# A language-model tower on one core: order of the first loads, rows of ones on ScalarE, and a return in four transfers

## The diff under test

The ids and types of group 0 are fetched first; then come the embedding constants, the relative tables and the weights. Their transfers count on four semaphores, and each engine waits for the one it needs where it needs it. The two type rows land in `mrows` instead of `rows`, and VectorE prepares position and type rows before the tables. The rows of ones in `ks` are written by ScalarE instead of GpSimd. `orel` is read back in four transfers of 32 partitions.

```diff
-        N_CONST = 16 * (6 + 5 + 2 + 2 + 1)
-        N_SETUP_G = 7
+        N_CONST = 16 * (6 + 4)
+        N_SETUP_G = 5
...
         @block.sync
         def _(sp):
-            def load(dst, src):
-                sp.dma_start(dst, src).then_inc(const_in, 16)
+            def load(dst, src, landed=const_in):
+                sp.dma_start(dst, src).then_inc(landed, 16)
...
-            for dst, src in ((w_q, wq), (w_k, wk), (w_v, wv), (w_r, wr_t), (w_fk, wk_t), (w_fv, wv_t)):
-                load(dst[:, :].rearrange("p (c n) -> p c n", c=CT), src.rearrange("(c p) n -> p c n", p=P))
-            load(pos0[:, :], pos)
+            fetch(0)
+            load(pos0[:, :], pos, embed_in)
+            load(mrows[:, 0:D], bass.AP(typ.tensor, 0, [[0, P], [1, D]]), embed_in)
+            load(mrows[:, D:2 * D], bass.AP(typ.tensor, D, [[0, P], [1, D]]), embed_in)
+            load(ekf[:, R - 1:3 * R], ek, tables_in)
+            load(eqf[:, R - 1:3 * R], eq, tables_in)
             load(gam[:, :], bass.AP(gamma.tensor, 0, [[0, P], [1, D]]))
             load(bet[:, :], bass.AP(beta.tensor, 0, [[0, P], [1, D]]))
+            for dst, src in ((w_k, wk), (w_q, wq), (w_v, wv), (w_r, wr_t), (w_fk, wk_t), (w_fv, wv_t)):
+                load(dst[:, :].rearrange("p (c n) -> p c n", c=CT), src.rearrange("(c p) n -> p c n", p=P))
             load(mur[:, :], mu_r)
             load(muk[:, :], mu_k)
-
-            load(rows[:, 0:D], bass.AP(typ.tensor, 0, [[0, P], [1, D]]))
-            load(rows[:, D:2 * D], bass.AP(typ.tensor, D, [[0, P], [1, D]]))
-
-            load(ekf[:, R - 1:3 * R], ek)
-            load(eqf[:, R - 1:3 * R], eq)
...
-            load(avt[:, :], bass.AP(ev_wide, 0, [[HD, P], [1, S * HD]]))
+            load(avt[:, :], bass.AP(ev_wide, 0, [[HD, P], [1, S * HD]]), avt_in)
...
-                    sp.dma_start(orel[:, :], bass.AP(o_dram.tensor, 0, [[32 * HB, 4], [P * HB, 32], [1, HD * HB]]))\
-                      .then_inc(orel_in, 16)
+                    for j in range(4):
+                        sp.dma_start(orel[32 * j:32 * (j + 1), :],
+                                     bass.AP(o_dram.tensor, 32 * j * HB, [[P * HB, 32], [1, HD * HB]]))\
+                          .then_inc(orel_in, 16)
...
         @block.gpsimd
-            pool.wait_ge(setup_g, 5)
-            for i in range(2):
-                gps.memset(ks[i][KR:KR1, :], 1.0).then_inc(setup_g, 1)
             pool.wait_ge(setup_g, N_SETUP_G)
-            pool.wait_ge(const_in, N_CONST)
-            pool.wait_ge(setup_v, N_SETUP_V)
...
         @block.scalar
             act.wait_ge(setup_g, N_SETUP_G)
+            for i in range(2):
+                nc.scalar.activation(ks[i][KR:KR1, :], vx[KR:KR1, 0:1].broadcast_to([NPART, HB * S]), ACT.Copy)\
+                    .then_inc(ones_in, 1)
+            act.wait_ge(const_in, N_CONST)
...
         @block.vector
-            dve.wait_ge(const_in, N_CONST)
+            dve.wait_ge(embed_in, 16 * 3)
+            link(vec.tensor_tensor(pos0[:, :], pos0[:, :], mrows[:, 0:D], ALU.add))
+            link(vec.tensor_tensor(dtype_[:, :], mrows[:, D:2 * D], mrows[:, 0:D], ALU.subtract))
+            dve.wait_ge(tables_in, 16 * 2)
...
-            link(vec.tensor_tensor(pos0[:, :], pos0[:, :], rows[:, 0:D], ALU.add))
-            link(vec.tensor_tensor(dtype_[:, :], rows[:, D:2 * D], rows[:, 0:D], ALU.subtract))
+            dve.wait_ge(const_in, N_CONST)
...
         @block.tensor
-            pe.wait_ge(const_in, N_CONST)
-            pe.wait_ge(setup_v, 4 + 3)
+            pe.wait_ge(setup_v, 2 + 4 + 3)
```

More of the change, by code:

```diff
@@ L214, in tower_kernel @@
         const_in = sem("const_in")
+        embed_in = sem("embed_in")
+        tables_in = sem("tables_in")
+        avt_in = sem("avt_in")
+        ones_in = sem("ones_in")
         setup_v = sem("setup_v")
@@ L402, in weigh_rel_out @@
                 if c == 0 and past(g):
-                    sp.wait_ge(orel_in, 16 * g)
+                    sp.wait_ge(orel_in, 64 * g)
                     apart(sp)
@@ L423, in store @@
                 sp.dma_start(out[g], h2[:, :].rearrange("p (b n) -> p b n", b=GB)).then_inc(stored, 16)
-            run(dict(fetch=fetch, q_third=q_third, k_third=k_third, weigh_rel_out=weigh_rel_out, store=store))
+            run(dict(fetch=lambda g: past(g) and fetch(g), q_third=q_third, k_third=k_third, weigh_rel_out=weigh_rel_out, store=store))
             sp.wait_ge(stored, 16 * NG)
@@ L467, in position @@
                 pool.wait_ge(words_in, 16 * GB * (g + 1))
+                if not past(g):
+                    pool.wait_ge(setup_v, 2)
                 gps.tensor_tensor(rows3, rows3, pos0[:, :].unsqueeze(1).broadcast_to([P, GB, D]), ALU.add)\
@@ L472, in gamma_ @@
                 pool.wait_ge(normed[0], GB * (g + 1))
+                if not past(g):
+                    pool.wait_ge(const_in, N_CONST)
                 if past(g, 3):
@@ L768, in combine @@
                 vec.reciprocal(rden[:, :], ot3[:, :, HD]).then_inc(rden_ready, 1)
-                dve.wait_ge(orel_in, 16 * (g + 1))
+                dve.wait_ge(orel_in, 64 * (g + 1))
                 vec.tensor_tensor(h2[:, :].rearrange("p (b h d) -> p b h d", b=GB, d=HD), ot4[:, :, :, 0:HD],
@@ L867, in k @@
             def k(g, e):
+                if not past(g):
+                    pe.wait_ge(const_in, N_CONST)
                 for bank, n in left("turn1", g, range(CT)):
@@ L880, in relq @@
                         pe.wait_ge(slots_in, 16 * (2 * SLOTS + NPART))
+                        pe.wait_ge(ones_in, 2)
                     pe.wait_ge(k_in, 16 * SLOTS * (g + 1))
@@ L950, in weigh_rel @@
             def weigh_rel(g, c):
+                if not past(g):
+                    pe.wait_ge(avt_in, 16)
                 bank, n = place("weigh_rel", g, c)
```

## What the kernel has to compute

```python
h = layernorm(word_emb[ids] + pos + type_emb[types]) * gamma + beta
# attention on x = layernorm(h); rel[l, m] = clip(l - m, -64, 64) + 64
logits = (q @ k.T + einsum('bhld,lmd->bhlm', q, Ek[rel])
          + einsum('bhmd,lmd->bhlm', k, Eq[rel])
          + einsum('lmd,lmd->lm', Eq[rel], Ek[rel])) * scale
attn = softmax(logits)
out = attn @ v + einsum('bhlm,lmd->bhld', attn, Ev[rel])
h = h + out
# feed-forward on x = layernorm(h), x_prev = x moved by one token
xr = mu_r * x + (1 - mu_r) * x_prev;  xk = mu_k * x + (1 - mu_k) * x_prev
h = h + sigmoid(xr @ W_r) * (square(relu(xk @ W_k)) @ W_v)
```

## Where the time went without the edit

| | |
|---|---|
| time, median of 3 (lowest to highest) | 2386.12 us (2383.64 to 2388.38) |
| profiled execution: time, span | 2390.26 us, 2388.4 us |
| busy: TensorE, VectorE, ScalarE, GpSimd | 90%, 69%, 59%, 48% |
| chain that ended last, by engine | TensorE 48%, VectorE 13%, DMA 13%, GpSimd 11%, issue 7%, SyncE's queue 4% |
| chain, some lines | landing of `tyt<-in_types` 8%, gather L462 6%, `o_dram<-xrk` 5%, SyncE's queue L408 3% |
| mean granted TensorE clock | 0.963 of full speed |

### Profiler output for the unedited kernel

The page is one execution under the profiler, slowest core; times in us unless marked ns, Lnnn a source line. Parts: engine busy times, 40 slices in busy tenths (PEclk is TensorE's granted clock), DMA queues, the critical chain, the costliest instruction groups (busy, mean ns, idle before and its releaser), DMA issues.

```text
span 2388.4 us, 74078 instructions
## 1 busy us (share of the span) xinstructions
PE 2143.7 (90%) x29954; PEld 1745.3 (73%) x29954; DVE 1644.1 (69%) x6587; ACT 1416.3 (59%) x2401; POOL 1148.0 (48%) x971
## 2 busy tenths in 40 slices
PE   0599999999999999999999999999999999999994
PEld 0477777787777777777777777778777777877873
DVE  2467777676777667767767777766777776777662
ACT  0366665566666566666566666656666656666661
POOL 4355555444655444554544455544455444445330
PEclk9799999999999999999999999999999999999997
DMA  2355454344454344445334545434444533444411
GB/s 66 89 117 116 98 123 103 90 102 116 102 117 118 83 102 110 108 106 124 88 92 110 117 101 121 112 91 100 108 111 106 125 86 92 110 116 99 116 37 45
DMA packets 243071, 243.22 MB, mean 102 GB/s; under 512 B 154363, under 2 KB 222123, under 8 KB 230315
## 3 DMA queue, kind: packets, MB, share of 16 engines
q1 hardware_dynamic: 236586, 221.70, 40.0%
q0 software_dynamic: 6144, 16.79, 2.6%
HBM read 137.66 MB, written 100.68 MB: 100 GB/s over the span
## 4 chain that ended last, share of the span: by engine, by line
PE 48%; DVE 13%; DMA 13%; POOL 11%; issue 7%; SPq 4%; ACT 1%; POOLq 0%; DVEq 0%; ACTq 0%
PE ps L829 16%; PE ps L848 11%; DMA tyt<-in_types 8%; PE ps L841 7%; POOL rows L462 6%; PE ps L937 5%; PE ps L913 5%; DMA o_dram<-xrk 5%; POOL h L493 3%; SPq L408 3%; DVE rq L750 3%; DVE bn L665 2%; PE ps L899 2%; DVE rows L674 2%; POOL rstd L451 1%
## 5 line engine op out<-in xcount | busy, mean ns | idle before, releaser
L488 POOL TENSOR_TENSOR rq<-rq,mx 128x512 f32<-128x512 f32 x512 | 552.3, 1094 | 726.5 <-DVE mx L750 722.0
L913 PE MATMUL ps<-ks,qs 96*128 96x128 bf16 x2048 | 506.0, 283 | 87.7 <-DVE mx L750 87.7
L750 DVE CUSTOM_DVE_ANT_0 rq<-ps,rq 128x128 f32<-128x128 f32 x2048 | 464.2, 284 | 93.8 <-PE ps L829 92.6
L505 ACT ACTIVATE rk<-ps 128x512 f32<-128x512 f32 x832 | 482.6, 632 | 61.5 <-PE ps L899 31.2
L829 PE MATMUL ps<-ident,rk 128*128 128x128 f32 x2048 | 514.2, 301 | 0.0
L829 PEld LDWEIGHTS ps<-ident,rk 128*128 128x128 f32 x2048 | 306.0, 149 | 53.0 <-issue 19.6
L913 PEld LDWEIGHTS ps<-ks,qs 96*128 96x128 bf16 x2048 | 241.1, 118 | 124.9 <-DVE mx L750 95.0
L829 PE MATMUL ps<-ident,rq 128*128 128x128 f32 x2048 | 322.3, 285 | 1.2 <-ACT rk L505 1.0
L562 ACT ACTIVATE rq<-rq 128x1024 f32<-128x1024 f32 x256 | 270.3, 1056 | 78.6 <-POOL rq L488 78.6
L829 PEld LDWEIGHTS ps<-ident,rq 128*128 128x128 f32 x2048 | 257.7, 149 | 50.4 <-issue 41.7
L505 ACT ACTIVATE parts<-ps 128x512 bf16<-128x512 f32 x256 | 148.5, 593 | 241.6 <-DVE ps L707 124.6
(11 more groups left out here) (82 smaller groups left out, 3790.5 us busy)
## 6 DMA issues: line engine op xcount, KB each, us to landing
o_dram<-xrk SPq DMA_DIRECT2D x128, 256.0 KB, 4.8
k_dram<-parts SPq DMA_DIRECT2D x64, 384.0 KB, 2.8
ks<-k_dram SPq DMA_DIRECT2D x64, 384.0 KB, 5.7
q_dram<-parts SPq DMA_DIRECT2D x64, 384.0 KB, 6.8
qs<-q_dram SPq DMA_DIRECT2D x64, 384.0 KB, 5.2
ks<-k_dram SPq DMA_DIRECT2D x64, 256.0 KB, 7.2
qs<-q_dram SPq DMA_DIRECT2D x64, 256.0 KB, 6.5
orel<-o_dram SPq DMA_DIRECT2D x32, 512.0 KB
```

What stands on the lines that cost most here:

```text
L488: gps.tensor_tensor(part, part, mx[:, GB * u:GB * (u + 1)].unsqueeze(2).broadcast_to([P, GB, S]), ALU.subtract).then_inc(centred, 1)
L505: return nc.scalar.activation(dst, src, ACT.Copy)
L750: ins = vec.tensor_tensor_reduce(out=rq3[:, n, :], in0=ps[bank][:, b * S:(b + 1) * S], in1=rq3[:, n, :], scale=1.0, scalar=LOWEST, op0=ALU ...
L913: mm(dst, qs4[g % 2][0:KR, u, :, b], ks4[g % 2][0:KR, u, :, b], start=True, stop=False)
```

## On the chip

The kernel now needs 3.1% less time.

| | before | after |
|---|---|---|
| time, median of 6 (lowest to highest) | 2385.65 us (2379.13 to 2389.14) | 2311.59 us (2310.78 to 2314.69) |
| ratio, 95% interval | | 0.9692 (0.9682 to 0.9703) |
| span of the profiled execution | 2388.4 us | 2309.6 us |
| span's start to the issue of the first return of relative values | 167.59 us | 133.42 us |
| from there to the issue of the last return (31 groups) | 2176.34 us | 2138.24 us |

By stage the gain of the two profiled executions is 34.2, 38.1 and 6.5 us, 78.8 together (the medians differ by 74.1).

A forecast was written before the change was run, and what follows sets the result against it. The prediction took TensorE to set the middle and a serial wait for group 0's words to set the start. Gains of 35 us at the start, 4.5 at the end and 8 in the middle, together 47, gave 2339 us, range 2320 to 2352.

The forecast's parts named there:

- The start: Kernel start: fetching group 0's ids first moves type step from 49.7 to about 15.5, table load leaves path; 35 us gained.
- the end: Kernel end: the return of relative values in four transfers takes about 4.5 us instead of 9.01; 4.5 us gained.
- the term of the middle: Middle groups: earlier landing of ids could free 30 us of GpSimd waits; against issue time and TensorE's hiding, 8 us counted.
- The feared side: Slower case, chance 0.02: four transfers no quicker, ids delayed 1.5 us in 31 groups, contention at the start; about 2397 us.

## Review

### Why the prediction was wrong

The kernel became 74 us faster (2385.65 to 2311.59 us); 47 us had been forecast, to 2339 us with a range down to 2320. The start and the end came out near their terms; the term of the middle was far too small, 8 us where 38.1 were measured.

**The start was right.** The forecast said that group 0's words wait behind the setup, and that fetching the ids first and taking the table load off the path gains 35 us. The first return of relative values is issued at 133.42 us instead of 167.59: 34.2 us. Three kernels with this start and another return, or another place of the fetch, issued it at 130.56 to 131.86, so the figure is good to some 3 us. The type step came at 17.36 us, not 15.5: from the first gather to words with positions the forecast allowed 11 us, and it took 12.8 (3.79 to 16.57). Up to 0.8 more came from VectorE, whose last cast took 2.32 us instead of 0.28 beside GpSimd's position add and ended at 16.72, with three small steps behind it. Moving the rows of ones to ScalarE is part of this: with them back on GpSimd, ahead of the first gather, the kernel took 2320.64 us, 9.1 more.

**The end was about right.** The forecast read the 9.01 us return as few DMA engines sharing the work and expected 4.5 us. Four transfers take 3.89 us from first issue to VectorE's start, 5.1 us less than the 9.03 of one, and the DMA share during the return rises from 0.21 to 0.58. The rest of the end adds 1.4 us. That smaller transfers alone do not make it quicker was shown by two transfers of 64 partitions with an outermost dimension of 2: the share fell to 0.13, the return took 14.1 us and the kernel 2508.75. The shares speak for the number of engines, as the forecast read it. The Trainium skill states the rule in "DMA: Bandwidth & Descriptors", section "Why a DMA increments its semaphore by 16 and not by 1": a transfer issued by SyncE uses the largest number of engines up to 16 that divides the slowest dimension of both access patterns, and the lowest-numbered ones. Dimensions of 4, 2 and 32 give 4, 2 and 16 engines by it, and the two halves of the two-transfer kernel the same 2. The shares agree for 4 (0.24 with one return) and 2 (0.13); for 16 the 0.58 shows only that more than 9 engines' worth was at work.

**The middle is the step that failed.** The forecast saw that GpSimd waits 30 us in all for ids and types queued behind the return, but then set 1.5 us more issue time per group against it, said without a row that TensorE hides part of it, and counted 8 us. It gave nothing for a faster return in the middle and nothing for the clock. The middle gained 38.1 us. With the return in one transfer again the kernel took 2353.80 us and its 31 middle groups 2176.12 us, as before the change: the four transfers are the main cause of the measured outcome, worth 42 us of the 74, and the new start the rest. Two things had been missed:

- Hardly anything hid the wait. With one return and the ids fetched ahead of it, GpSimd's wait for types (29.3 us with one return alone) was gone and the middle was 28.0 us shorter. GpSimd's list has the residual right behind the gathers, VectorE's list has the statistics of that residual ahead of the next logits, and TensorE has only three logit banks. So with the change 29.7 us less wait on GpSimd became 31.4 less on VectorE and 31.6 less on TensorE at the logits (24.9 less over all its waits). The page before said it: the landing of the types was 8% of the chain that ended last, 191 us, or some 22 landings of 8.5 us in 31 groups. A wait that the chain passes through in most groups is paid in most groups.
- TensorE's clock came on top. In a group before the change it fell to 0.50 (1.2 GHz) behind an idle 3.12 us; in the same group after, behind 1.7 us, it stayed at 1.00. Over the 31 groups the same matmuls took 13.2 us less busy time, at a granted clock of 0.98 instead of 0.97. That, with 24.9 us less idle, is the 38.1. Busy time of this stretch went with the mean clock of the execution elsewhere too: 2048.36 us at 0.965 with one return, 2036.11 at 0.973 with the change, 2032.46 at 0.977 with the ones back on GpSimd. But that last stretch was no shorter (2137.93 us), so the 13.2 is a part of the sum and not shown to be worth as much alone.

With one return but the ids fetched ahead of it the kernel took 2323.14 us and the middle 2148.14: the queueing of the ids is 28 us of the middle's 38. The cause of the other 10 stays open. VectorE then met the return late in 25 places, 17.8 us in all, as it did in only 2 (1.1 us) while the ids were late too; but fetching the ids first also made the return leave 1.2 us later in a group, and the slow return was not tried without that.

**The feared side did not come.** SyncE needs longer to issue four transfers: the fetch of ids came 1.85 us after the first return issue, instead of 0.70 (medians of 29 groups), 1.15 more where the forecast had feared 1.5. But the types landed 2.0 us after their issue instead of 8.5, and no gather waited for them, so the delay did not show.

### What to carry to other kernels

Look at the outermost dimension of every large transfer and compare its DMA share with 16 engines: a share of a quarter, as here, points to few engines, and a small transfer issued behind it on the same queue can pay for it (8.5 us to the landing of the types instead of 2.0). When the chain that ended last passes through such a landing in most groups, count its idle time in full, follow it through the in-order lists of the engines behind it, and look whether TensorE's clock falls after the waits. When one limit is lifted, ask which lies next: here, with the ids early and the return still slow, VectorE met the return late, and 10 of the 38 us stayed away.

### What the runs showed of the hardware that had not been expected

GpSimd stopped VectorE. With GpSimd filling the rows of ones, a VectorE copy of 16x63 elements took 6.88 us instead of 0.18 and ended as the fill did (17.30 and 17.26 us); in the changed kernel a cast beside the position add took 2.32 instead of 0.28 and ended at 16.72, as the add did at 16.57. The Trainium skill says in "SBUF — State Buffer", section "Who interferes with whom", that copies and casts of VectorE can take a port pair that GpSimd uses too, and that whoever comes first holds it for its whole instruction; both pairs of times agree. The fill itself took as long on ScalarE (13.94 us) as on GpSimd (13.84), and beside it there VectorE's copies took 0.18 to 0.41 us.

Two transfers on 2 engines, by the share, moved 512 KB in 14.1 us, not in twice the 9.1 of one transfer on 4; so each of the 2 engines did more per microsecond than each of the 4 (DMA rates of 46 GB/s in all on 2 and 70 on 4). Why was not tried.
